# Gates folded into the projection and MLP weights on GpSimd, and a new order of VectorE's work in each group

**Trace summary.** One profiled execution on the slowest core, in us unless ns is written; L12 is line 12 of the kernel. 1 busy time (PEld: TensorE's weight loads), 2 busy tenths in 40 slices (PEclk: granted clock), 3 DMA queues, 4 the chain that ended last, 5 costly groups with the idle time before them and its releaser, 6 DMA issues.

```text
span 731.8 us, 11129 instructions
## 1 busy us (share of the span) xinstructions
PE 519.6 (71%) x3506; PEld 318.4 (44%) x3506; DVE 452.8 (62%) x1421; ACT 318.7 (44%) x454; POOL 258.2 (35%) x638
## 2 busy tenths in 40 slices
PE   2594768754725737549958967976996768989766
PEld 2370321432413414226635744653674436566544
DVE  7415595768867777675567575666667675553421
ACT  0212422442623625436746826945673732524201
POOL 6100134556554555554433542452353330000000
PEclk9855575675856857767987966986898875757856
DMA  7234120610200201102000200010020020000000
GB/s 204 89 101 143 38 53 26 197 53 22 73 14 0 75 1 47 28 12 63 1 1 2 62 13 0 27 50 1 1 74 1 2 73 1 2 1 1 1 24 8
DMA packets 47451, 29.04 MB, mean 40 GB/s; under 512 B 6004, under 2 KB 45462, under 8 KB 47268
## 3 DMA queue, kind: packets, MB, share of 16 engines
q1 hardware_dynamic: 47394, 28.34, 13.5%
HBM read 22.28 MB, written 5.94 MB: 39 GB/s over the span
## 4 chain that ended last, share of the span: by engine, by line
PE 46%; DVE 26%; issue 12%; POOL 10%; ACT 4%; SPq 1%; DMA 1%; POOLq 0%; DVEq 0%; ACTq 0%
PE A L1813 10%; PE D L1833 5%; PE O L1660 3%; DVE nm L1112 3%; PE D L1621 3%; PE D L1747 3%; DVE sc L1122 2%; DVE vb L1320 2%; PE A L1818 2%; PE D L1844 2%; DVE xh L1046 2%; POOL qsc L725 2%; PE A L1646 2%; POOL qsc L720 2%; DVE Pt L1184 2%
## 5 line engine op out<-in xcount | busy, mean ns | idle before, releaser
L910 ACT ACTIVATE PT<-A 128x1024 f32<-128x1024 f32 x96 | 98.1, 1022 | 94.1 <-PE A L1646 93.8
L1813 PE MATMUL A<-h2T,W 128*128 128x256 f32 (+1 forms) x240 | 95.1, 491 | 1.6 <-ACT h2F L881 1.2
L840 ACT CAST sc<-D 128x512 bf16<-128x512 f32 x96 | 55.7, 584 | 85.4 <-PE D L1621 85.3
L1621 PE MATMUL D<-KS,QS 54*128 54x256 bf16 x384 | 45.6, 320 | 61.0 <-DVE nm L1112 56.3
L1112 DVE TENSOR_REDUCE nm<-D 128x2 bf16<-128x512 f32 x96 | 66.3, 691 | 25.6 <-PE D L1621 24.7
L718 POOL TENSOR_SCALAR qsc<-vb 64x1 f32<-64x1 f32 x64 | 19.4, 303 | 176.4 <-DVE vb L1320 176.4
L1660 PE MATMUL O<-PT,V 128*32 128x256 f32 x768 | 68.4, 479 | 7.0 <-DVE ob L1149 5.9
L690 POOL TENSOR_TENSOR rstd<-ve,mhalf 128x2 f32<-128x2 f32 x24 | 18.7, 780 | 151.2 <-DVE ve L1038 151.2
L1833 PE MATMUL D<-W,G 128*128 128x144 f32 (+1 forms) x480 | 65.9, 288 | 1.6 <-ACT G L870 1.3
L1833 PEld LDWEIGHTS D<-W,G 128*128 128x128 f32 (+1 forms) x480 | 60.9, 190 | 7.6 <-issue 4.1
L1813 PEld LDWEIGHTS A<-h2T,W 128*128 128x128 f32 (+1 forms) x240 | 44.7, 233 | 25.7 <-issue 21.5
(11 more groups left out here) (264 smaller groups left out, 1039.4 us busy)
## 6 DMA issues: line engine op xcount, KB each, us to landing
parts_scratch<-parts SPq DMA_DIRECT2D x36, 144.0 KB
QS<-parts_scratch SPq DMA_DIRECT2D x144, 36.0 KB
KS<-parts_scratch SPq DMA_DIRECT2D x144, 36.0 KB
W<-in_L_cond_w_dram SPq DMA_DIRECT2D x10, 288.0 KB
gates<-gates_scratch SPq DMA_DIRECT2D x3, 576.0 KB, 5.5
W<-in_L_cond_W_dram SPq DMA_DIRECT2D x1, 1134.0 KB
WF<-in_L_cond_w_dram SPq DMA_DIRECT2D x5, 216.0 KB
x<-in_x_dram SPq DMA_DIRECT2D x4, 144.0 KB, 2.7
```

The source lines that it names most:

```text
L840: release(nc.scalar.copy(sc[:, h // 2, :, :], D(name)[:, :].rearrange("p (n k) -> p n k", n=NT)), name)
L910: release(nc.scalar.activation(PT[:, n % NPT, :, :], A(name)[:, :, :], ACT.Exp, scale=SCALE), name)
L1621: last = mm(d[e][:, k * T:(k + 1) * T], QS[i][rows, h // 2, k * P:(k + 1) * P], KS[i][rows, h // 2, :], start=True, stop=True)
L1813: mm(o, W1[L][:, e, c * P:c * P + rows], h2T[:, :], start=True, stop=False)
```

**Timings so far.**

| what | value |
|---|---|
| time, median of 3 runs | 729.9 us (726.72 to 731.58) |
| the profiled execution's own time, its span | 733.54 us, 731.8 us |
| busy: TensorE, VectorE, ScalarE, GpSimd | 519.6, 452.8, 318.7, 258.2 us |
| a unit of layer 0 (276 to 323 us): TensorE busy, VectorE busy, granted clock | 28.88 us, 33.85 us, 0.71 |
| a unit with the experts (431 to 492 us): the same | 49.44 us, 39.05 us, 0.81 |
| GpSimd waiting for VectorE's spread column (64 steps) | 176.4 us |

**Computes.**

```python
for L in range(3):                      # x: [4, 256, 144]
    sh1, sc1, gate1, sh2, sc2, gate2 = split(silu(c) @ W_ada[L] + b_ada[L], 6)
    h = layernorm(x) * (1 + sc1) + sh1
    x = x + gate1 * (attention(h, 16 heads of 9) @ W_proj[L] + b_proj[L])
    h = layernorm(x) * (1 + sc2) + sh2
    if L == 1:                          # top 2 of 4 experts
        mlp = sum(cw[e] * (gelu(h @ w1[e] + b1[e]) @ w2[e] + b2[e]) for e in range(4))
    else:
        mlp = gelu(h @ w1 + b1) @ w2 + b2
    x = x + gate2 * mlp
U = qr(P)[0]                            # P: [144, 64]
R = expm(skew(silu(c) @ W.T + b))       # one 64x64 rotation per sample
out = x + ((x @ U) @ R - x @ U) @ U.T
```

**Patch.** GpSimd multiplies the projection's weights by the gate into a new tile before each projection (group 2), and the second MLP matrix into another one (group 6) where a layer has no experts. VectorE then adds the products in PSUM to x itself; with experts it applies the gate to the mixture and adds it. On VectorE the QR piece, the cutting of weights and the first half of the odd heads' maxima go to the end of their group, on GpSimd a QR step goes behind everything else of its group, and TensorE transposes the maxima after the last values. The diff, cut to its core (new tiles, semaphores and the replaced waits on them are left out):

```diff
-    ODD_AT = {4: (0, 4), 7: (4, 8)}
+    ODD_AT = 4
+    GATED_AT = 2, 6
...
 # GpSimd
-            def residual(n):
-                u, b = n // 2, (n // 2) % B
...
-                nc.gpsimd.tensor_tensor(x[:, b, :, :], x[:, b, :, :], tmp[:, :, :], ALU.add).then_inc(x_new, 1)
+            def gated_projection(u):
...
+                if u >= 1:
+                    written(pool, ("proj", u - 1))
+                nc.gpsimd.tensor_tensor(Wpg[:, :, :], Wp[:, L, :, :],
+                                        gates[:, L, b, 0, :].unsqueeze(1).to_broadcast([P, OG, C]),
+                                        ALU.mult).then_inc(wpg_done, 1)
+            def gated_mlp(u):
...
+                n = gated_before(u)
+                if n >= 1:
+                    written(pool, ("fc2", u - 1 if b else B - 1, 0))
+                nc.gpsimd.tensor_tensor(W2g[:, 0:FC, :], W2[L][:, 0, 0:FC, :],
+                                        gates[:, L, b, 1, :].unsqueeze(1).to_broadcast([P, FC, C]),
+                                        ALU.mult).then_inc(w2g_done, 1)
+                nc.gpsimd.tensor_tensor(W2g[0:FR + 1, FC, :], W2[L][0:FR + 1, 0, FC, :],
+                                        gates[0:FR + 1, L, b, 1, :], ALU.mult).then_inc(w2g_done, 1)
...
                 for g in range(H // 2):
-                    if u < NU:
-                        for name in rotation_jobs(u, g)[0]:
-                            rotation(name)
-                    if g == 0 and u + 2 < 2 * B or g == SPREAD_AT + 1 and 2 * B <= u + 2 < NU:
+                    if g == 1 and u + 2 < 2 * B or g == SPREAD_AT + 1 and 2 * B <= u + 2 < NU:
                         third_parts(u + 2)
-                    if u >= 1 and g == mlp_end(u):
-                        residual(2 * u - 1)
+                    if u < NU and g == GATED_AT[0]:
+                        gated_projection(u)
+                    if u < NU and g == GATED_AT[1] and EXPERTS[u // B] == 1:
+                        gated_mlp(u)
...
                     if u + 3 < NU and g == norm_at(u)[0]:
                         deviation(LN_ORDER.index((1, u + 3)))
+                    if (u, g) in QR_AT:
+                        rotation(("qr", QR_AT[u, g]))
 # VectorE
-                release(gated(2 * u, D(name)[:, 0:NT * C].rearrange("p (n c) -> p n c", n=NT),
-                              gates[:, u // B, b, 0, :]), name)
-                used(dve, name)
-                nc.vector.tensor_tensor(x[:, b, :, :], x[:, b, :, :], tmp[:, :, :], ALU.add).then_inc(x_new, 1)
+                added(name)
+            def added(name):
+                b = name[1] % B
+                release(nc.vector.tensor_tensor(x[:, b, :, :], x[:, b, :, :],
+                                                D(name)[:, 0:NT * C].rearrange("p (n c) -> p n c", n=NT), ALU.add), name)
...
                 for g in range(H // 2):
                     if g == 2 and u >= 1 and (u - 1) // B != 1:
                         cut_mlp_input(u - 1)
-                    if g == H // 2 - 1 and u + 3 < NU and norm_at(u)[1] < g:
-                        cut_input(u + 3)
                     for i in range(3):
                         if u + 1 < NU:
                             for h in scores_at(u, g, i)[::2]:
                                 maxima(u + 1, h)
-                            if i == 0 and g in ODD_AT:
-                                odd_maxima(u + 1, *ODD_AT[g])
...
                         if i == 0 and u < NU:
-                            for name in rotation_jobs(u, g)[0]:
+                            for name in on_array(rotation_jobs(u, g)[0]):
...
                         if i == 1 and u >= 1:
                             for e in mlp_at(u - 1, g)[1]:
                                 mixture(u - 1, e)
+                    if u + 1 < NU and g == H // 2 - 1:
+                        odd_maxima(u + 1, HP // 2, HP)
+                    if g == H // 2 - 1 and u + 3 < NU and norm_at(u)[1] < g:
+                        cut_input(u + 3)
...
-                    if (u, g) in CUT_AT:
-                        cut_weights(CUT_AT[u, g])
...
                     if u + 3 < NU and g == norm_at(u)[0]:
                         norm_1(u + 3)
+                    if (u, g) in QR_AT:
+                        rotation(("qr", QR_AT[u, g]))
+                    if (u, g) in CUT_AT:
+                        cut_weights(CUT_AT[u, g])
+                    if u + 1 < NU and g == ODD_AT:
+                        odd_maxima(u + 1, 0, HP // 2)
                 if u < NU:
                     divide(u, OG - 1)
...
 # TensorE
-                    if g == H // 2 - 1 and u + 1 < NU:
-                        maxima(u + 1)
...
                 if u < NU:
                     values(u, HG - 1)
+                if u + 1 < NU:
+                    maxima(u + 1)
```

More of the change, by code:

```diff
@@ L257, in cond_sequence_kernel @@
         G = sb("G", [P, 2, FC + 1, T])
-        tmp = sb("tmp", [P, NT, C])
+        Wpg = sb("Wpg", [P, OG, C])
+        W2g = sb("W2g", [P, FC + 1, C])
         acc = sb("acc", [P, NT, C])
@@ L348, in cond_sequence_kernel @@
         FmI = sb("FmI", [DR, B, DR])
-        Gm = sb("Gm", [DR, B, C])
+        Gm = W1[1][0:DR, 0, :].rearrange("p (b c) -> p b c", b=B)
         M = Wqkv[:, :, :].rearrange("p l n -> p (l n)")[:, 0:B * C].rearrange("p (b c) -> p b c", b=B)
@@ L369, in cond_sequence_kernel @@
         mixed = sem("mixed")
+        wpg_done = sem("wpg_done")
+        w2g_done = sem("w2g_done")
         F_done = sem("F_done")
@@ L474, in remainder, with mlp_added, gated_before @@
                 used(eng, ("qk", u, j))
+        def mlp_added(eng, u):
+            if EXPERTS[u // B] > 1:
+                eng.wait_ge(x_new, u % B + 1)
+            else:
+                used(eng, ("fc2", u, 0))
+        def gated_before(u):
+            return sum(EXPERTS[k // B] == 1 for k in range(u))
         def shuffles(j):
@@ L700, in third_parts @@
                                             parts[0:CH[L], 1, a:b, :], ALU.subtract).then_inc(p3_done, 1)
-            def residual(n):
-                u, b = n // 2, (n // 2) % B
[L704 to L707, removed]
-                nc.gpsimd.tensor_tensor(x[:, b, :, :], x[:, b, :, :], tmp[:, :, :], ALU.add).then_inc(x_new, 1)
+            def gated_projection(u):
+                L, b = u // B, u % B
+                if b == 0:
+                    pool.wait_ge(w_in[L], W_IN[L])
+                    pool.wait_ge(gates_in[L], 16)
+                if u >= 1:
[4 more added lines that the diff above has]
+            def gated_mlp(u):
+                L, b = u // B, u % B
+                if b == 0:
+                    pool.wait_ge(m_in[L], M_IN[L])
+                n = gated_before(u)
[6 more added lines that the diff above has]
+                                        gates[0:FR + 1, L, b, 1, :], ALU.mult).then_inc(w2g_done, 1)
             def rotation(name):
@@ L1059, in norm_1 @@
                 else:
-                    dve.wait_ge(x_new, 2 * (u - B) + 2)
+                    mlp_added(dve, u - B)
                 moments(u % B)
@@ L1130, in residual @@
                 written(dve, name)
-                b = u % B
-                if b == 0:
-                    dve.wait_ge(gates_in[u // B], 16)
-                release(gated(2 * u, D(name)[:, 0:NT * C].rearrange("p (n c) -> p n c", n=NT),
-                              gates[:, u // B, b, 0, :]), name)
-                used(dve, name)
-                nc.vector.tensor_tensor(x[:, b, :, :], x[:, b, :, :], tmp[:, :, :], ALU.add).then_inc(x_new, 1)
[L1139 to L1143, removed]
+                added(name)
[3 more added lines that the diff above has]
+                                                D(name)[:, 0:NT * C].rearrange("p (n c) -> p n c", n=NT), ALU.add), name)
             def divide(u, q):
@@ L1385, in mixture @@
                     if e == NE - 1:
-                        gated(2 * u + 1, acc[:, :, :], gates[:, L, b, 1, :]).then_inc(mixed, 1)
-                else:
-                    release(gated(2 * u + 1, D(name)[:, 0:NT * C].rearrange("p (n c) -> p n c", n=NT),
-                                  gates[:, L, b, 1, :]), name)
+                        if b == 0:
+                            dve.wait_ge(gates_in[L], 16)
+                        nc.vector.tensor_tensor(acc[:, :, :], acc[:, :, :],
+                                                gates[:, L, b, 1, :].unsqueeze(1).to_broadcast([P, NT, C]),
+                                                ALU.mult).then_inc(mixed, 1)
+                        dve.wait_ge(mixed, b + 1)
+                        nc.vector.tensor_tensor(x[:, b, :, :], x[:, b, :, :], acc[:, :, :], ALU.add).then_inc(x_new, 1)
+                else:
+                    added(name)
             for u in range(2):
@@ L1418, in _ @@
                 if u >= 1:
-                    dve.wait_ge(x_new, 2 * u - 1)
+                    used(dve, ("proj", u - 1))
                     moments((u - 1) % B)
@@ L1479, in _ @@
```

(23 more changed lines are left out.)

**Outcome.** Change in run time: +1.8%.

The changed kernel takes 742.75 us (median of 4 runs, 741.10 to 747.75), against 730.74 us (726.72 to 732.18) for the kernel before: ratio 1.0185, 95% interval 1.012 to 1.025. (The ratios are taken over the fast runs of both kernels and differ a little from the quotient of the medians, here 1.016.) It is slower; the interval leaves open whether by 2%. The profiled execution took 741.10 us with a span of 739.4 us; that of before took 733.54 us. So the two traces stand 7.6 us apart where the medians stand 12.0 us apart, and the traces tell where the loss arises better than its full size.

A forecast was written before the change was run, and what follows sets the result against it. The QR chain between VectorE and GpSimd bounds layer 0; with experts TensorE bounds most of a unit, and QR steps, division and projection its tail. 10 - 4 - 4, or about 2 us more, gives 732 us, range 718 to 744.

The forecast's parts named there:

- 10 us lost in units 5 to 7: Units 5 to 7, with experts: two QR steps instead of one before the last division, 3.5 us each, some 10 us slower.
- 4 us gained in layer 0: Layer 0: less gating and divisions freed from the maxima's transposes give back 1 to 2 us a unit, some 4 us.
- 4 us gained behind unit 7: Layer 2: less gating, the direct addition at the very end and the later transposes give 4 us back.
- The tail of a unit with experts: End of units 5 to 7: QR steps from 482.8 over 487.7 to 492.6, division near 493.8 instead of 490.25; 3.5 us lost each.
- Layer 2 has hardly any QR step: Layer 2: with hardly any QR step, it was counted as giving 4 us back.
- a QR step to follow the one before it after 4.6 to 5 us: Layer 0: this QR chain between VectorE and GpSimd bounds the time; group 3's step 4.6 us, next piece at about 302.6 us.
- The gating of the MLP matrix: GpSimd, group 6: an estimated 2 us of work in its part of the QR step, costing 0.5 to 1.5 us.
- The very end: End of the kernel: the direct addition there is one of three sources of the 4 us given back in layer 2.

**Why the prediction was right about the tail and wrong about the time.**

The main cause of the loss is the place of VectorE's piece of the QR chain: it now stands behind the rest of its group. In units 5 to 8 two round trips instead of one therefore come between the experts' products and the last division (a round trip is VectorE's piece, GpSimd's eight instructions and the wait until VectorE's next piece). The gating is not the cause. With the gating alone on the kernel before, the time fell to 720.84 us; with the new orders as well it is 742.75 us, so the orders cost 21.9 us; some 10 us gained and 21.9 lost make the 12.0 us by which the median rose. With the QR piece put back to the start of its group, and the second half of the odd heads' maxima and the cutting of the next input back ahead of it, everything else as changed, the kernel took 717.41 us, 25.3 us less. Of this, by the traces, 6.4 us arise up to the projection of unit 4, 10.9 in units 5 to 8 and 5.3 in unit 9. With the QR piece moved to the end of its group and nothing else, the kernel before rose to 753.66 us.

The forecast was 732 us with a range of 718 to 744: 10 us lost in units 5 to 7, 4 us gained in layer 0, and 4 us gained behind unit 7. In the traces the first came to 9.9 us, the second to 5.4, and behind unit 7 the kernel lost 3.0 us instead of gaining 4. Point by point:

- The tail of a unit with experts was said to hold two round trips to GpSimd of some 4.9 us before the last division, and 3.5 us to be lost per unit: right in mechanism and size. In the changed kernel the pieces stand at 484.52, 489.14 and 493.77 us, and units 5, 6 and 7 grew by 3.0, 4.0 and 2.9 us. With the gating alone these units and unit 8 took 233.9 us; with the QR piece last in them as well, 246.3 us; in the changed kernel 246.2 us.
- The step that failed is "Layer 2 has hardly any QR step", by which the loss was counted in units 5 to 7 only and 4 us were given back behind them. Unit 8 has all seven QR steps and grew by 2.1 us, and unit 9 has the last three and grew by 5.1 us. In unit 9 the pieces came at 581.61, 593.66 and 597.91 us instead of 566.41, 575.58 and 583.49: 15.2, 18.1 and 14.4 us later, where the unit started 6.7 us late. The piece stands behind all that VectorE does for TensorE in its group, and this work waits for TensorE in turn; TensorE then waits for the end of the QR decomposition, which came 3.9 us later within the unit. With the QR piece back at the start of its group in units 5 to 9 alone, the changed kernel took 731.97 us, 10.8 us less.
- Layer 0 was to gain 4 us, and the size is nearly right: 5.4 us to the projection of unit 4, 3.8 us counted from the projection of unit 0. That is in part luck, for two sizes that the forecast did not have offset each other. The gating alone gained 5.3 us from the projection of unit 0 to that of unit 4, and moving the QR piece alone lost 7.3 us there, where the forecast put the cost of its new place at nothing. The forecast took a QR step to follow the one before it after 4.6 to 5 us; in fact the step of group 3 took 8.89 us before the change, behind the MLP product and its detour, and takes 4.57 us (293.17 to 297.74) now. Most of that was lost again on the step of group 1, 8.18 us (279.90 to 288.08) instead of 5.11, because VectorE served TensorE's scores, and waited for them, before the next piece. (Some 1 us of it is a preparation of weights that only this unit has; in units 1 to 3 this step took 7.8 to 8.2 us without it.)
- The gating of the MLP matrix was thought to cost 0.5 to 1.5 us in GpSimd's part of the chain, at worst 2. The row update beside it does take 1.52 instead of 0.33 us, but what the gating replaces, a multiplication on VectorE and the detour through GpSimd's addition, is worth more: alone it gained some 10 us.
- The very end was to gain by the direct addition. It gave back 4.9 us, but some 3.3 us of that is TensorE's clock in the rotation of the first samples (below).

Two things stay open. That the place of the piece costs the 5.1 us of unit 9 rests on kernels that moved it in other units too: unit 9 took 59.7 and 61.1 us in the two that have it last there and 55.2 to 57.1 in all others. And the profiled pair differs by 7.6 us, where the medians differ by 12.0. Without the 3.3 us of the clock at the end the pair would stand some 10.9 us apart, an estimate; whether the other executions had that clock at the end is not known.

**What to carry to other kernels.**

In this kernel, where two engines pass a chain back and forth, the piece that hands over belongs ahead of work that doesn't depend on it, and the piece that waits belongs behind it: what counts at each place is how much of the partner's time is filled, and what stands between the last wait and the work that TensorE needs next. Moves of single pieces don't add up: the QR piece last cost 22.5 us by itself, and put back alone in the changed kernel it saved only 2.5 us, with overlapping ranges, since two pieces that had filled the wait now stood behind it; with these two put back as well it saved 25.3 us.

**What the runs showed of the hardware.**

The clock granted to TensorE fell at different points of the tail in different kernels. The view of windows, for the 15 us from the projection of unit 11 on, columns: stretch, length, busy time with instructions of TensorE, weight loads, VectorE, ScalarE, GpSimd, granted clock, DMA share, GB/s. First the kernel before:

```profile
690.79:705.79 15.00, 12.29 (x39) 8.17 (x39) 3.97 (x10) 0.00 (x0) 0.00 (x0) 0.50 0.06 20
```

The kernel after:

```profile
703.31:718.31 15.00, 11.38 (x44) 7.41 (x44) 4.41 (x13) 0.00 (x0) 0.00 (x0) 0.67 0.06 20
```

The first was granted 0.50 (1.2 GHz) throughout, the second 0.67 as a mean, with 1.00 (2.4 GHz) in its first 5 us, and did more of the same work in the same time. In the 20 us before, TensorE had been busy for 17.0 us in both, mostly at 1.00, and had then stood idle for 1.9 us; why the clock fell sooner in one is not shown. From that projection to the first matmul of the last MLP it is 22.6 us before and 19.3 us after. The gating alone has 19.3 us too, and the changed kernel with the QR piece back has 22.6 us at 0.50, with the same code in this stretch. So 3.3 us of a kernel's time can hang on the clock of one short stretch, and should not be credited to the change in the code there.
